# Cross-attention products of a decoder layer on f32 operands instead of f16 halves

### Which function is being tuned?

```python
x = x + _L0_attn_ref(_layernorm(x), W_kqv, W_proj, q_norm_w, k_norm_w)
x = x + _L0_xattn_ref(_layernorm(x), ctx_1024, ctx_1024, ctx_1024)   # ctx: (8, 1024, 256)
x = x + _L0_ffn_ref(_layernorm(x), ...)                              # 8 experts, 2 per token, and a shared one

def _L0_xattn_ref(x, w1, v1, w2):
    h1 = jnp.einsum('eth,efh->etf', x, w1)
    h2 = jnp.einsum('eth,efh->etf', x, v1)
    g = jax.nn.gelu(h1, approximate=False) * h2
    return jnp.einsum('etf,efh->eth', g, w2)
```

### Which lines change?

The context and the transposed activations stay f32 and go straight into the matmuls: `hidden` has 2 matmuls for a slice instead of 6, `xout` 8 for a tile instead of 24. The casts and subtractions that made the halves of context, activations and gated slices are gone, with the waits on them. The gated slices have eight buffers instead of four. The context of a batch is loaded within that batch, after the second group's maxima; the shared expert's weights come into a buffer of their own.

```diff
-                    if g == 1 and not last:
-                        sp.wait_ge(ctx_hi_ready, at(b, 4, 4))
-                        sp.wait_ge(ctx_lo_ready, at(b, 8, 8))
-                        sp.sem_inc(passed, 1)
-                        load_ctx(b + 1)
+                    if g == 1 and not first:
+                        load_ctx(b)
...
-            def xT_low(b, j):
-                dve.wait_ge(x2T_hi, at(b, NT, j + 1))
-                nc.vector.tensor_tensor(xT_lo[:, :, j * P:(j + 1) * P],
-                                        ps[:, 6 + j % 2, 0:C].rearrange("p (k t) -> p k t", k=KC),
-                                        xT_hi[:, :, j * P:(j + 1) * P], ALU.subtract).then_inc(x2T_lo, 1)
...
             def activate(b, f):
                 dve.wait_ge(gelu_ready, at(b, NF, f + 1))
-                if f >= 4:
-                    dve.wait_ge(act_lo_ready, at(b, NF, f - 3))
-                nc.vector.tensor_tensor(act[:, f % 4, :], ps[:, HIDDEN_BANK[f % 3], :], gelu[:, f % 2, :], ALU.mult).then_inc(act_ready, 1)
+                nc.vector.tensor_tensor(act[:, f, :], ps[:, HIDDEN_BANK[f % 3], :], gelu[:, f % 2, :], ALU.mult).then_inc(act_ready, 1)
...
 # ScalarE, begin
-                sc.wait_ge(ctx_loaded, at(b, 32, 32))
-                for w in range(2):
-                    for c in range(2):
-                        nc.scalar.copy(ctx_hi[:, w, c * 1024:(c + 1) * 1024],
-                                       ctx_in[:, w, c * 1024:(c + 1) * 1024]).then_inc(ctx_hi_ready, 1)
...
 # ScalarE, finish, after the gelu of each slice
-                    if f >= 1:
-                        sc.wait_ge(act_ready, at(b, NF, f))
-                        nc.scalar.copy(act_hi[:, f - 1, :], act[:, (f - 1) % 4, :]).then_inc(act_hi_ready, 1)
...
 # GpSimd, begin
-                for w in range(2):
-                    for c in range(4):
-                        pool.wait_ge(ctx_hi_ready, at(b, 4, 2 * w + c // 2 + 1))
-                        q = slice(c * 512, (c + 1) * 512)
-                        nc.gpsimd.tensor_tensor(ctx_lo[:, w, q], ctx_in[:, w, q], ctx_hi[:, w, q],
-                                                ALU.subtract).then_inc(ctx_lo_ready, 1)
...
 # GpSimd, finish
-                for f in range(NF):
-                    pool.wait_ge(act_hi_ready, at(b, NF, f + 1))
-                    nc.gpsimd.tensor_tensor(act_lo[:, f, :], act[:, f % 4, :], act_hi[:, f, :],
-                                            ALU.subtract).then_inc(act_lo_ready, 1)
...
             def hidden(b, f):
                 if f == 0:
-                    pe.wait_ge(x2T_lo, at(b, NT, NT))
-                    pe.wait_ge(ctx_lo_ready, at(b, 8, 8))
+                    pe.wait_ge(x2T_ready, at(b, NT, NT))
+                    pe.wait_ge(ctx_loaded, at(b, 32, 32))
...
-                    for w, a in ((ctx_cols[0], xT_hi), (ctx_cols[0], xT_lo), (ctx_cols[1], xT_hi)):
-                        ins = nc.tensor.matmul(ps[:, HIDDEN_BANK[f % 3], :], w[:, k, f * P:(f + 1) * P], a[:, k, :],
-                                               start=(n == 0), stop=(n == 5))
+                    ins = nc.tensor.matmul(ps[:, HIDDEN_BANK[f % 3], :], ctx_cols[:, k, f * P:(f + 1) * P], x2T[:, k, :],
+                                           start=(k == 0), stop=(k == KC - 1))
...
             def xout(b, i, more=False):
...
-                        pe.wait_ge(act_lo_ready, at(b, NF, f + 1))
-                    for n, (a, w) in enumerate(((act_hi, 0), (act_hi, 1), (act_lo, 0))):
-                        ins = nc.tensor.matmul(ps[:, OUT_BANK[i], 0:C], a[:, f, i * P:(i + 1) * P], ctx_rows[w][:, f, :],
-                                               start=(f == 0 and n == 0), stop=(f == NF - 1 and n == 2))
+                        pe.wait_ge(act_ready, at(b, NF, f + 1))
+                    ins = nc.tensor.matmul(ps[:, OUT_BANK[i], 0:C], act[:, f, i * P:(i + 1) * P], ctx_rows[:, f, :],
+                                           start=(f == 0), stop=(f == NF - 1))
```

More of the change, by code:

```diff
@@ L140, in decoder_kernel @@
         ctx_in = carve_w([P, 2, 2048], F32)
[L141 to L144, removed]
+        shared_in = carve_w([P, 2, 2048], F32)
+        x2T = carve_k([P, KC, T], F32)
         gelu = carve_o([P, 2, T], F32)
-        act = carve_o([P, 4, T], F32)
-        act_hi = carve_o([P, NF, T], F16)
-        act_lo = carve_o([P, NF, T], F16)
+        act = carve_o([P, NF, T], F32)
         xh = carve_k([P, NT, 2 * C], F16)
@@ L151, in decoder_kernel @@
         logits = sb("logits", [P, B * NT, E], F32)
-        ctx_rows = [t[:, 0, :].rearrange("p (f c) -> p f c", f=NF) for t in (ctx_hi, ctx_lo)]
-        ctx_cols = [t[:, 1, :].rearrange("p (k f) -> p k f", k=KC) for t in (ctx_hi, ctx_lo)]
+        ctx_rows = ctx_in[:, 0, :].rearrange("p (f c) -> p f c", f=NF)
+        ctx_cols = ctx_in[:, 1, :].rearrange("p (k f) -> p k f", k=KC)
         weights = weights_region[:].rearrange("p (w h e n) -> p w h e n", w=2, h=2, e=E)
@@ L307, in decoder_kernel @@
         tr2_done = sem("tr2_done")
[L308 to L311, removed]
+        x2T_ready = sem("x2T_ready")
         h_done = sem("h_done")
@@ L314, in decoder_kernel @@
         act_ready = sem("act_ready")
-        act_hi_ready = sem("act_hi_ready")
-        act_lo_ready = sem("act_lo_ready")
         out_done = sem("out_done")
@@ L400, in batch @@
                         load_x(b + 1)
-                    if g == 1 and not last:
-                        sp.wait_ge(ctx_hi_ready, at(b, 4, 4))
-                        sp.wait_ge(ctx_lo_ready, at(b, 8, 8))
-                        sp.sem_inc(passed, 1)
-                        load_ctx(b + 1)
-                    if g == 1 and last:
-                        sp.wait_ge(ctx_hi_ready, at(b, 4, 4))
-                        sp.wait_ge(ctx_lo_ready, at(b, 8, 8))
+                    if g == 1 and not first:
+                        load_ctx(b)
+                    if g == 2 and last:
                         for w, name in enumerate(("swu", "swd")):
-                            sp.dma_start(ctx_in[:, w, :], A[name]).then_inc(stage_in[w], 16)
+                            sp.dma_start(shared_in[:, w, :], A[name]).then_inc(stage_in[w], 16)
                 if last:
@@ L758, in finish @@
                 norm2(b, 2)
-                xT_low(b, 0)
                 norm2(b, 3)
-                xT_low(b, 1)
                 if more:
                     aug_low(n, 0)
-                xT_low(b, 2)
-                xT_low(b, 3)
-                if more:
                     rope_in(n, 2)
-                    if False:
-                        aug_low(n, 0)
                     rope_in(n, 3)
@@ L1096, in norm2_T @@
                 sc.wait_ge(tr2_done, at(b, NT, i + 1))
-                nc.scalar.copy(xT_hi[:, :, i * P:(i + 1) * P],
-                               ps[:, 6 + i % 2, 0:C].rearrange("p (k t) -> p k t", k=KC)).then_inc(x2T_hi, 1)
+                nc.scalar.copy(x2T[:, :, i * P:(i + 1) * P],
+                               ps[:, 6 + i % 2, 0:C].rearrange("p (k t) -> p k t", k=KC)).then_inc(x2T_ready, 1)
             def xh_high(b, i):
@@ L1133, in finish @@
                             q = slice(c * SPLIT, (c + 1) * SPLIT)
-                            nc.scalar.copy(w_shared[:, w, 0, q], ctx_in[:, w, q]).then_inc(w_hi_done, 1)
+                            nc.scalar.copy(w_shared[:, w, 0, q], shared_in[:, w, q]).then_inc(w_hi_done, 1)
                 if more:
@@ L1152, in finish @@
                     rope_root(n, 3)
[L1153 to L1158, removed]
-                    if f >= 1:
-                        sc.wait_ge(act_ready, at(b, NF, f))
-                        nc.scalar.copy(act_hi[:, f - 1, :], act[:, (f - 1) % 4, :]).then_inc(act_hi_ready, 1)
+                for f in range(NF):
+                    sc.wait_ge(h_done, at(b, NF, f + 1))
+                    if f >= 2:
+                        sc.wait_ge(act_ready, at(b, NF, f - 1))
+                    nc.scalar.activation(gelu[:, f % 2, :], ps[:, HIDDEN_BANK[f % 3], :], ACT.Gelu).then_inc(gelu_ready, 1)
                     if more:
@@ L1299, in split_shared @@
                     q = slice(c * SPLIT, (c + 1) * SPLIT)
-                    nc.gpsimd.tensor_tensor(w_shared[:, w, 1, q], ctx_in[:, w, q], w_shared[:, w, 0, q], ALU.subtract).then_inc(w_lo_done, 1)
+                    nc.gpsimd.tensor_tensor(w_shared[:, w, 1, q], shared_in[:, w, q], w_shared[:, w, 0, q], ALU.subtract).then_inc(w_lo_done, 1)
             def begin(b):
-                for w in range(2):
-                    for c in range(4):
-                        pool.wait_ge(ctx_hi_ready, at(b, 4, 2 * w + c // 2 + 1))
-                        q = slice(c * 512, (c + 1) * 512)
-                        nc.gpsimd.tensor_tensor(ctx_lo[:, w, q], ctx_in[:, w, q], ctx_hi[:, w, q],
-                                                ALU.subtract).then_inc(ctx_lo_ready, 1)
                 for h in range(CUT):
@@ L1521, in tr2 @@
                 if i >= 2:
```

(13 more changed lines are left out.)

### Where does the old version spend its time?

One profiled execution on the slowest core, in us unless ns is written; L12 is line 12 of the kernel. 1 busy time (PEld: TensorE's weight loads), 2 busy tenths in 40 slices (PEclk: granted clock), 3 DMA queues, 4 the chain that ended last, 5 costly groups with the idle time before them and its releaser, 6 DMA issues.

```text
span 1566.2 us, 34377 instructions
## 1 busy us (share of the span) xinstructions
PE 1286.6 (82%) x10106; PEld 860.7 (55%) x10107; DVE 1061.1 (68%) x2802; ACT 740.4 (47%) x1406; POOL 795.8 (51%) x1245
## 2 busy tenths in 40 slices
PE   4777878868777777787787799887899999999993
PEld 2335335344353353353433466555788888888883
DVE  7878888788788887887894565444456565656562
ACT  4554745665556546645555466464223232323230
POOL 5454653654545536545544417765355555555551
PEclk8799898998998989989988899999899999999997
DMA  4200301103003003021030335554223232322234
GB/s 131 69 1 14 109 0 54 68 0 114 8 0 122 0 18 104 0 74 48 0 108 15 139 128 130 148 134 124 54 47 47 47 47 47 46 44 47 46 47 124
DMA packets 60628, 98.06 MB, mean 63 GB/s; under 512 B 7583, under 2 KB 51053, under 8 KB 58045
## 3 DMA queue, kind: packets, MB, share of 16 engines
q1 hardware_dynamic: 43533, 76.80, 15.4%
q0 software_dynamic: 17024, 20.53, 8.3%
HBM read 70.11 MB, written 31.60 MB: 65 GB/s over the span
## 4 chain that ended last, share of the span: by engine, by line
PE 47%; DVE 20%; issue 12%; POOL 9%; ACT 7%; DMA 4%; DVEq 1%; ACTq 0%; SPq 0%; POOLq 0%
PE ps L1776 13%; PE ps L1762 13%; PE ps L1505 4%; POOL slot_dram L1355 3%; PE ps L1550 3%; DVE ps L635 3%; DMA work_region<-in_wu 3%; PE ps L1442 2%; ACT weights_region L1119 2%; DVE work_region L635 2%; PE ps L1493 2%; PE ps L1471 2%; ACT weights_region L1089 2%; PE ps L1695 2%; POOL rstd L1255 2%
## 5 line engine op out<-in xcount | busy, mean ns | idle before, releaser
L1237 ACT ACTIVATE work_region<-ps,bup 128x256 f32<-128x256 f32 x312 | 131.0, 471 | 319.7 <-PE ps L1762 315.0
L635 DVE CUSTOM_DVE_ANT_0 ps<-ps,work_region 128x512 f32<-128x512 f32 (+3 forms) x512 | 234.3, 526 | 13.7 <-PE ps L1471 13.2
L1776 PE MATMUL ps<-weights_region,work_region 128*128 x1872 | 218.4, 273 | 5.6 <-issue 1.0
L1762 PE MATMUL ps<-work_region,weights_region 128*128 128x256 f16 x1872 | 213.0, 274 | 1.1 <-DVE work_region L993 1.1
L1089 ACT ACTIVATE weights_region<-ps 128x512 f32<-128x512 f32 (+1 forms) x256 | 167.3, 700 | 67.8 <-PE ps L1493 63.1
L1776 PEld LDWEIGHTS ps<-weights_region,work_region 128*128 128x128 f16 x1872 | 177.5, 98 | 37.7 <-issue 16.6
L1762 PEld LDWEIGHTS ps<-work_region,weights_region 128*128 x1872 | 184.2, 98 | 23.6 <-issue 1.3
L1291 POOL TENSOR_SCALAR_AFFINE_SELECT weights_region<-weights_region 128x128 f32<-128x128 f32 x512 | 135.3, 297 | 82.1 <-ACT weights_region L1089 81.7
L1401 POOL DMA_INDIRECT res_dram<-work_region,g_dest x78 | 134.7, 1726 | 81.8 <-DVE work_region L1015 63.9
L1471 PE MATMUL ps<-weights_region 128*128 128x512 f16 (+3 forms) x512 | 136.9, 357 | 31.3 <-DVE work_region L635 28.6
L1255 POOL TENSOR_TENSOR rstd<-mv,minus_half 128x1 f32<-128x1 f32 x96 | 61.4, 642 | 144.2 <-DVE mv L529 144.2
(11 more groups left out here) (155 smaller groups left out, 2373.4 us busy)
## 6 DMA issues: line engine op xcount, KB each, us to landing
work_region<-in_x SPq DMA_DIRECT2D x16, 512.0 KB, 5.4
weights_region<-in_ctx SPq DMA_DIRECT2D x8, 1024.0 KB, 5.6
weights_region<-in_ctxT SPq DMA_DIRECT2D x8, 1024.0 KB, 7.7
work_region<-in_wu SPq DMA_DIRECT2D x8, 1024.0 KB, 7.0
work_region<-in_wd SPq DMA_DIRECT2D x8, 1024.0 KB, 8.6
x_dram<-work_region SPq DMA_DIRECT2D x8, 512.0 KB, 2.9
xh_dram<-work_region SPq DMA_DIRECT2D x8, 512.0 KB, 2.9
xt_dram<-work_region SPq DMA_DIRECT2D x8, 512.0 KB, 3.9
```

Of the source, the lines that this page charges most:

```text
L635: ins = nc.vector.tensor_tensor_reduce(ps[:, 3 + r, c:c + w], ps[:, 3 + r, c:c + w], mask[:, T - w:T], 1.0, -BIG, ALU.add, ALU.max, mx[:, ...
L1237: nc.scalar.activation(m_gelu[:, q % 2, f % 2, :], ps[:, q, (f % 2) * MB:(f % 2 + 1) * MB], ACT.Gelu, bias=bup[:, bass.ds(e, 1), f:f + 1]. ...
L1762: ins = nc.tensor.matmul(ps[:, f // 2, (f % 2) * MB:(f % 2 + 1) * MB], weights[:, 0, w, bass.ds(e, 1), c:c + P].rearrange("p o n -> p (o n)"),
L1776: ins = nc.tensor.matmul(ps[:, 4 + u, i * C:(i + 1) * C], a[:, f, i * P:(i + 1) * P], weights[:, 1, w, bass.ds(e, 1), f * C:(f + 1) * C].r ...
```

### What were the times without the change?

| | |
|---|---|
| time, median of 3 runs (lowest to highest) | 1570.03 us (1567.95 to 1575.16) |
| the profiled execution: its time, its span | 1567.95 us, 1566.2 us |
| TensorE matmul busy (PE) | 1286.6 us, 82% |
| VectorE busy (DVE) | 1061.1 us, 68% |
| ScalarE busy (ACT) | 740.4 us, 47% |
| GpSimd busy (POOL) | 795.8 us, 51% |
| chain that ended last | PE 47%, DVE 20%, issue 12%, POOL 9%, ACT 7%, DMA 4% |

### Faster or slower?

New time over old: 0.9842, so faster.

The changed kernel takes 1543.94 us (median of 4 runs, 1543.68 to 1545.63) against 1568.99 us for the kernel before (4 runs, 1564.94 to 1575.16). The ratio is 0.9842 with a 95% interval of 0.9819 to 0.9865: faster by 25 us, twice the 13 us that were forecast. The profiled execution has a span of 1542.4 us.

What follows compares the result with a forecast made beforehand. No engine was taken as full for long: the batch end is a chain through TensorE, VectorE, ScalarE and GpSimd. 1570 - 17 (seven batches) + 4 (last batch) = 1557 us, range 1543 to 1572.

Steps and rivals of the forecast that it cites:

- the attention stage's term: Before the first exponential: ScalarE no longer casts the context for 3.88 us, input ready near 164.1, 1.4 us more a batch.
- The f32 prices: TensorE, context products: an f32 product of 256 columns leaves two records of about 0.23 us each, 0.46 us a product.
- the TensorE work that they add: Eight hidden slices (1.3 to 1.7 us each) and four output tiles (2.7 to 3.5): some 6.5 us more a batch.
- The forecast's case for a slower kernel: Hidden stage already TensorE-bound: all 6.5 us on the path, some 4.5 back, 8 batches at 2 us, 1586 us; slower 0.10.
- The net of the context products: Hidden slices and output tiles: first tile ends about 3 us earlier, three others give back 2.3, about 1 us remains.
- The earlier start of the hidden slices: Before the hidden products: four VectorE subtractions (0.42 us each) leave the chain, so these should start 1.3 us earlier.
- The last batch: Nothing to overlap: its 48 hidden products, 12.8 us, grow by a third, its outputs too; net 4 us slower.
- Seven batches at 2.4 us: Context products (about 1 us) and earlier first exponential (1.4 us) together give 2.4 us in each of seven batches, 17 us.

### Why the forecast had the direction and half the size

**The main cause.** The change is worth 25 us (1569.0 to 1543.9). The largest part of what it gains comes from taking GpSimd's subtractions out of the batches, which held up VectorE. With the context subtractions alone put back on GpSimd the kernel took 1562.2 us. With these and the row maxima's small casts moved from VectorE to ScalarE it took 1543.4 us. So it was not the subtractions' own time, and not the causal masks that GpSimd makes after them. It was a VectorE cast of 128x8 values, 0.16 to 0.18 us when free, that was held beside them and took up to 1.20 us; VectorE's maxima, TensorE's scores and all behind waited for it. In the context products the same was seen on the subtraction of the rope halves, 632 ns on average before and 422 ns after. With the halves of activations and gated slices put back the kernel took 1573.0 us, and without GpSimd's part of them 1553.1 us. How much of this last difference, 20 us, is VectorE held, and how much is TensorE waiting for GpSimd's last subtraction before the output tiles, is not shown.

Against the gain stands the price of the f32 products, 33 us: with three f16 products in place of each f32 one the changed kernel took 1510.8 us. That is 58 us less than the kernel before, which has as many f16 products and the casts, subtractions and waits of the halves besides.

The Trainium skill ("SBUF — State Buffer", section "SBUF: two separate sides") says that VectorE and GpSimd share a pair of SBUF ports as an exclusive lock. A VectorE operation needs it when it runs in a 2-port mode, or when it reads two SBUF tensors while GpSimd's operation reads SBUF too; whichever of the two engines starts first holds it for the whole instruction, and the other one waits. This case's traces agree: a GpSimd subtraction takes about 1.16 us, the longest cast 1.20 us, the rope subtraction reads two SBUF tensors, and ScalarE's cast took 0.19 to 0.20 us all 64 times in the same place. In which mode the VectorE cast ran no trace shows.

**The step that failed** was the attention stage's term: "ScalarE no longer casts the context for 3.88 us before the first exponential ... 1.4 us more". The stage, from the last output tile to the next projection, gave 2.6 us a batch on average (57.2 to 54.4 us in batch 4), and mostly for another reason. With ScalarE's casts alone put back the kernel took 1545.0 us, 1 us more: in batch 4 of its trace the first exponential came 1.2 us later and the stage took 0.6 us longer, since the heads behind it caught up in part. GpSimd's eight context subtractions, worth 18 us, were put at nothing in the forecast, without a reason; that they stood beside VectorE's chain was not looked at. Two casts of 128x8 values that took 1.84 us together were in the trace before.

Part of that stage's gain may be TensorE's clock; this is not shown. In the kernel before its granted clock was 0.64 and then 0.71 in two successive stretches of 5 us around the held cast (`PEclk`, the value before the last two of each line), while TensorE was busy 4.3 and 3.6 us of 5:

```profile
587.00:592.00 5.00, 4.33 (x18) 1.81 (x18) 4.64 (x24) 4.87 (x7) 5.00 (x6) 0.64 1.03 338
592.00:597.00 5.00, 3.55 (x19) 1.76 (x17) 4.56 (x13) 2.70 (x5) 5.00 (x13) 0.71 0.22 79
```

In the changed kernel the same part of the batch reads:

```profile
566.00:571.00 5.00, 4.45 (x20) 1.71 (x18) 4.68 (x20) 2.17 (x5) 1.08 (x4) 0.62 0.84 280
571.00:576.00 5.00, 4.08 (x24) 1.48 (x23) 4.97 (x25) 3.80 (x7) 2.69 (x10) 1.00 0.43 143
```

The granted clock is back at 1.00, its upper level of 2.4 GHz, one stretch earlier. VectorE is busy over 4.5 us of 5 in all four stretches, so the low clock need not have been on the path.

**What held.** The f32 prices (0.43 to 0.45 us for 512 columns of one record, 0.23 for 256) were right, and with them the TensorE work that they add: 6.5 us a batch were forecast, and slices of 1.79 against 1.38 us and tiles of 3.67 against 2.78 us make 6.9. About half of it, 3.2 us a batch, was on the path. The forecast's case for a slower kernel was that TensorE would already be bound in the hidden slices. It was: in batch 4 TensorE was busy without a gap from 527 to 552 us, where before it had waited 0.5 to 2.7 us for VectorE four times. But that case gave only 4.5 us a batch, 36 us in all, for the work and waits taken away, and they were worth 58.

The net of the context products was forecast as 1 us a batch and was 1.1 in batch 4 (48.7 to 47.6 us from projection to fourth output tile) and 1.55 on average. It was the difference of two larger terms, of which the activation side alone was worth 29 us in the changed kernel. The earlier start of the hidden slices, forecast as 1.3 us, was 0.9 to 1.0 in four of seven batches and 2.6 in one, and came out as 0.7 us later in two, where the last transposes now wait for ScalarE's copy. The last batch was forecast to lose 4 us and lost 4.4, with some luck: its hidden products were to grow by a third and grew by 22% (12.8 to 15.7 us).

**The sum, forecast and measured.** Seven batches at 2.4 us were forecast, 17 us; they gave 4.2 us on average (29 us): 1.2 us a batch more than forecast in the attention stage and 0.55 more in the context products. Another 1.0 us was gained before the first projection, 4.4 us were lost in the last batch and 2.1 us in the shared and routed experts, whose code hardly differs: 24 us of span in the profiled executions.

**What stays open.** Put back one at a time in the changed kernel, the halves of activations and gated slices are worth 29 us, the context subtractions 18 and the context casts 1: 48 us, where all of them together were worth 58 us beside f16 products. Why the parts do not add up was not found, and all of them together beside f32 products were not run.

### What carries over to other kernels?

When a change takes work off GpSimd, look at VectorE's operations beside it: those with two SBUF inputs, and small copies and casts, whose duration in the trace is far above its minimum. Where they stand on the path, their surplus is a price of GpSimd's work, even if nothing waits for its result. If GpSimd's work must stay, moving the small VectorE copy that stands on the path to ScalarE can be worth as much as removing the work (18 us here, either way). An engine that starts a stage late costs less than its delay where another engine sets the pace behind it: ScalarE's 1.2 us cost 0.6 us here.

### What was unexpected in the hardware?

A VectorE cast of 128x8 values took from 0.157 to 1.196 us in one kernel and at most 0.30 us in the kernel without GpSimd's tensor subtractions beside it. GpSimd's masks (0.29 us each) did little to it: in the changed kernel, which keeps them, its mean was 179 ns. The same cast on ScalarE took 0.188 to 0.199 us in all 64 cases, beside GpSimd's subtractions or not. GpSimd's context subtractions themselves were not slowed beside VectorE in the kernel before: each of the 64 took 1.148 to 1.167 us.
